# Attention scores of two head groups at a time on opposite partition halves, in a decoder-layer kernel

## The chip, the cores and the metric

One Trainium2 chip, all 8 cores, each running the same program on its own 4 of the 32 batches. The metric is the device time of the slowest core, in microseconds (us). Engines: PE is TensorE, DVE is VectorE, ACT is ScalarE, POOL is GpSimd, SP is SyncE.

## The reference

One decoder layer over x of 32 x 128 x 256, with 16 heads of 16: self-attention with a causal mask, cross-attention onto a context of 32 x 128 x 256 with a bias matrix `side` per batch and a key mask, and an FFN whose weights are made ternary and whose rows are rounded to 8 bits.

```
x = x + attn(layernorm(x)) @ Wo1.T
    s = q @ k.T / 4, causal;  softmax(s) @ v              per head
x = x + xattn(layernorm(x), ctx) @ Wo2.T + bo
    kp = ctx @ Wk.T + bk;  vp = kp @ Wv.T + bv            v comes from k
    s = q @ kp.T + side + key mask;  softmax(s) @ vp      per head
x = x + bitlinear(silu(bitlinear(xn, w_gate)) * bitlinear(xn, w_up), w_down)
    bitlinear(a, w): round(a * 127 / max|a|), w rounded to -1, 0, 1 by mean|w|
```

## The kernel before

A core works on 8 units: units 0 to 3 are the self-attention of its 4 batches, units 4 to 7 their cross-attention. A unit has 16 heads, handled in 4 groups of 4 (`HG`, `NG`); the scores of a group fill one PSUM bank, 128 x 512.

Each unit's scores are computed twice. The plain ones (`scores(u, g)`, queries on the partitions) go to `s_bank[g % 2]`; DVE takes the negated row maximum of each head (`row_max`, L940), and `split_max` makes two bf16 parts of it (`nm`). PE turns the maxima (`turn_max`, L418), ACT copies them to `nm_t` (`maxima`, L711). Then `turned_scores(u, g)` computes the scores with the keys on the partitions into `st_bank[g % 2]`, adds the negated maxima by matmuls of `head_rows` with `nm_t` (L438), and ACT takes the exponential twice (`exps`: `p_hi` in f16 at L716, `p_full` in f32 at L718). POOL subtracts them (`rests`, L1244, 128 x 512), and `weighted_values(u, g)` multiplies both parts with v, 12 matmuls of 17 columns per group (L460 to L462).

Queries and keys are held in f16 parts, stacked on 64 partitions (`stack_of`): heads 0 to 7 on partitions 0 to 63, heads 8 to 15 on partitions 64 to 127. So a score matmul of one head contracts over 64 partitions. Each group has four of them: L406 for the plain ones, L442 for the turned ones. The mask or bias is one matmul of 512 columns with an identity over 128 partitions: L412 (causal, bf16) or L409 (`pos_n`, 4-byte) for the plain ones; L435 (causal) or L430 and L432 (`pos_hi`, `pos_lo`) for the turned ones. L438 contracts over 32 partitions. In the trace, 64\*128, 32\*128 and 128\*128 behind a matmul's names are these partitions and the columns of the weights.

The order of the work is written out by hand for each engine, as one `step(t)` for t = 0 to 6 and a `last_steps()`. Step t does the turned scores of unit t, the plain ones of unit t + 1, weighted values of units t - 1 and t, the normalisation, turn and output projection (`turn_y`, `project`, L470 and L479) of unit t - 1, and what follows unit t - 2: the queries of the cross-attention (`turn_query_rows` L488, `cross_queries` L505, `pick_queries` L377) or the FFN (`turn_ffn_rows` L525, `gate_up` L545). Semaphores tie the engines together: `max_done` counts row maxima, `mt_ready` the copies of turned maxima, `exp_done` the groups exponentiated, `pl_done` the groups subtracted. `scores(u, g)` waits until the group two before it has been reduced, `turned_scores(u, g)` until the group two before it has been exponentiated.

ACT makes the FFN weights ternary in pieces between its other work: `weight_size` (L742) and `round_weight` (L748), placed by the tables `SIZE_AFTER` and `ROUND_AFTER` with key (step, group), and DVE clips them (`ternary_weight`, by `CLIP_AFTER`). `SUMS_STEP` says in which step PE sums the sizes (L501).

Of the kernel before, what the change touches and what calls it, by code (L numbers as in the profile page):

```python
# [66 lines left out]
SIZE_AFTER = {(1, 0): ((0, 0),), (1, 3): ((0, 1), (1, 0), (1, 1)), (4, 2): ((2, 0),), (4, 3): ((2, 1),)}  # L67
ROUND_AFTER = {(2, 3): (0, 0), (3, 0): (0, 1), (3, 1): (1, 0), (3, 2): (1, 1), (6, 0): (2, 0), (6, 1): (2, 1)}
# [5 lines left out]
SUMS_STEP = {2: (0, 1), 5: (2,)}  # L74
# [7 lines left out]
def is_self(u):  # L82
    return 0 <= u < B
# [29 lines left out]
def build(nc, a):  # L113
    with ExitStack() as ctx:
# [18 lines left out]
        head_bits = sb("head_bits", [2 * H, H * P], U16)  # L133
# [43 lines left out]
        nm_t = [sb(f"nm_t{j}", [2 * H, T], BF16) for j in range(2)]  # L177
# [25 lines left out]
        filler_set, const_set, ones_set, bias_scaled, ident_ready = sem("filler_set"), sem("const_set"), sem("ones_set"), sem("bias_scaled"), sem("ident_ready")  # L203
# [72 lines left out]
        def _(sp):  # L276
# [22 lines left out]
            sp.dma_start(head_bits[:, :], a["head_bits"]).then_inc(masks_in, 16)  # L299
# [36 lines left out]
        def _(pe):  # L336
# [47 lines left out]
            def scores(u, g):  # L384

                out = s_bank[g % 2]
                wait(pe, max_done, u * NG + g - 1)  # L390
                if g == 0:
# [7 lines left out]
                    else:  # L399
                        pe.wait_ge(pick_act, 2 * (u + 1))  # L400
                        pe.wait_ge(pick_dve, 2 * (u + 1))
                        if u == 0:
                            pe.wait_ge(masks_in, 48)
                for j in range(HG):
                    hd = g * HG + j
                    nc.tensor.matmul(out[:, j * T:(j + 1) * T], stack_of(u, 0, hd), stack_of(u, 1, hd), start=(j == 0),  # L406
                                     stop=False, skip_group_check=True)
                if is_cross(u):
                    last = nc.tensor.matmul(out[:, :], ident_r[:, :], over_heads(pos_n[:, u % B, :]),  # L409
                                            start=False, stop=True, skip_group_check=True)  # L410
                else:
                    last = nc.tensor.matmul(out[:, :], ident_bf, over_heads(causal[:, 0, :]),  # L412
                                            start=False, stop=True, skip_group_check=True)
                last.then_inc(s_ready, 1)
# [6 lines left out]
            def turned_scores(u, g):  # L421

                out = st_bank[g % 2]
                wait(pe, exp_done, u * NG + g - 1)
                if g == 0:
                    pe.wait_ge(mt_ready, u + 1)
                    if is_cross(u):
                        pe.wait_ge(post_lo, 1)
                if is_cross(u):
                    nc.tensor.matmul(out[:, :], ident_r[:, :], over_heads(pos_hi[:, u % B, :]),  # L430
                                     start=True, stop=False, skip_group_check=True)
                    nc.tensor.matmul(out[:, :], ident_r[:, :], over_heads(pos_lo[:, u % B, :]),  # L432
                                     start=False, stop=False, skip_group_check=True)
                else:
                    nc.tensor.matmul(out[:, :], ident_bf, over_heads(causal[:, 1, :]),  # L435
                                     start=True, stop=False, skip_group_check=True)
                for j in range(HG):
                    nc.tensor.matmul(out[:, j * T:(j + 1) * T], head_rows[:, g * HG + j, :], nm_t[u % 2][:, :],  # L438
                                     start=False, stop=False, skip_group_check=True)
# [134 lines left out]
            def step(t):  # L574
# [18 lines left out]
                if prev:  # L593
                    weighted_values(t - 1, 3)
# [811 lines left out]
```

## Time and profile before

| | us |
|---|---|
| Median of 2 runs (lowest, highest) | 153.15 (152.57, 153.74) |
| The profiled execution, its own time | 153.6 |
| Its span on the slowest core, 5 | 151.8 |
| Spans of the 8 cores | 149.5 to 151.8 |
| PE, DVE, ACT, POOL busy on core 5 | 139.1, 102.3, 93.8, 75.4 |

The page shows one execution on the slowest core. A row of the timeline gives the start, the time from the first start to the last end of the merged instructions, the engine, the line, and in brackets the idle time before with what ended it. Matmuls are pipelined, so the time from one row's start to the next row's start says what a row costs PE, and the duration beside it is longer. PEclk is the granted clock of PE as a share of full speed.

### The profile page before, as it was taken

To read this page: it belongs to the slowest core of one execution; us is meant where nothing else is said; L and a number is where in the kernel's file an instruction comes from. 1 tells how busy PE (TensorE), PEld (TensorE's weight loads), DVE (VectorE), ACT (ScalarE), POOL (GpSimd) and SP (SyncE) were. 2 spreads that over 40 slices of the span, in tenths; PEclk is the share of its full clock that TensorE was granted. 3 is DMA by queue.
4 is the path that set the end of the run, shared out by engine and by line. 5 is a ranking of instruction groups with operands and counts; after the bars stand their busy time and mean duration, and the time that the engine had idled before them with its cause. 6 is when DMAs were issued, how large, how long until landed. Compare 5 with 4: busy or idle time off the path is not lost.

```text
span 151.8 us, 3454 instructions; the slowest of 8 cores (149.5 to 151.8 us)
## 1 busy us (share of the span) xinstructions
PE 139.1 (92%) x1365; PEld 96.5 (64%) x1365; DVE 102.3 (67%) x244; ACT 93.8 (62%) x181; POOL 75.4 (50%) x83
## 2 busy tenths in 40 slices
PE   6438999999999999999999999999999999778982
PEld 2126778775657696867677677786666657444651
DVE  2396197865659756358839937546874899989862
ACT  2213836426588686559895377455677486889960
POOL 1153884104476863708538556372533976715330
PEclk9955699999999999789999999999999999999999
DMA  3998988810004395000000810000000000000112
GB/s 107 222 270 253 236 185 249 292 66 6 0 0 137 77 138 73 0 0 4 2 0 4 241 40 0 0 4 0 0 2 4 0 0 4 0 0 2 39 35 69
DMA packets 8656, 10.49 MB, mean 69 GB/s; under 512 B 1312, under 2 KB 7456, under 8 KB 8512
## 3 DMA queue, kind: packets, MB, share of 16 engines
q1 hardware_dynamic: 7680, 9.41, 23.6%
q10 hardware_dynamic: 960, 0.85, 2.2%
q8 instruction: 11, 0.18, 0.5%
q14 instruction: 5, 0.04, 0.1%
HBM read 9.21 MB, written 1.05 MB: 68 GB/s over the span
## 4 chain that ended last, share of the span: by engine, by line
PE 72%; DVE 8%; SPq 7%; DMA 5%; ACT 5%; issue 2%; DVEq 0%; ACTq 0%
PE bank L377 7%; PE bank L442 7%; PE bank L438 7%; PE bank L406 7%; DMA nan_col<-in_mask_t 5%; PE bank L479 5%; PE bank L409 5%; PE bank L412 3%; PE bank L505 3%; PE bank L366 3%; PE bank L430 3%; PE bank L545 3%; PE bank L432 2%; PE bank L435 2%; PE bank L460 2%
## 5 line engine op out<-in xcount | busy, mean ns | idle before, releaser
L1244 POOL TENSOR_TENSOR p_lo<-p_full,p_hi 128x512 f16<-128x512 f32 x32 | 37.4, 1171 | 45.2 <-ACT p_full L718 45.2
L716 ACT ACTIVATE p_hi<-bank 128x512 f16<-128x512 f32 x32 | 19.1, 597 | 23.2 <-PE bank L442 23.0
L940 DVE TENSOR_REDUCE neg_max<-bank 128x4 f32<-128x512 f32 x32 | 21.6, 687 | 15.2 <-PE bank L409 9.1
L718 ACT ACTIVATE p_full<-bank 128x512 f32<-128x512 f32 x32 | 19.0, 593 | 0.0
L438 PEld LDWEIGHTS bank<-nm_t,head_bits 32*128 32x128 bf16 x128 | 7.1, 93 | 11.4 <-issue 11.4
L438 PE MATMUL bank<-nm_t,head_bits 32*128 32x128 bf16 x128 | 12.5, 217 | 0.0
L479 PE MATMUL bank<-wo,yt 128*128 128x256 f32 x32 | 9.0, 404 | 1.0 <-ACT yt L722 1.0
L1289 POOL TENSOR_TENSOR c<-c,gate 128x512 f32<-128x512 f32 x5 | 6.5, 1318 | 5.5 <-DVE gate L1017 5.5
L339 PE MATMUL bank<-filler 128*128 128x512 bf16 x25 | 7.9, 450 | 1.5 <-DVE filler L1182 1.5
L377 PE MATMUL bank<-q_parts,pick 128*128 128x128 f16 x128 | 8.5, 219 | 0.2 <-DVE q_parts L1213 0.2
L409 PE MATMUL bank<-pos_n,ident_r 128*128 128x512 f32 x16 | 8.0, 501 | 0.0
L377 PEld LDWEIGHTS bank<-q_parts,pick 128*128 128x128 f16 x128 | 7.3, 98 | 0.9 <-issue 0.4
L894 ACT CAST stack_self<-bank 128x512 f16<-128x512 f32 x8 | 4.7, 590 | 4.1 <-PE bank L377 4.0
L1174 DVE CAST stack_self<-bank 128x512 f16<-128x512 f32 x8 | 5.5, 686 | 2.3 <-PE bank L377 2.3
L430 PE MATMUL bank<-pos_hi,ident_r 128*128 128x512 f32 x16 | 6.9, 432 | 0.0
L479 PEld LDWEIGHTS bank<-wo,yt 128*128 128x128 f32 x32 | 5.4, 189 | 2.2 <-ACT yt L722 1.2
L460 PE MATMUL bank<-v_self,p_hi 128*128 128x17 f16 x64 | 6.5, 173 | 0.0
L772 ACT ACTIVATE tanh<-bank,gate_scale 128x512 f32<-128x512 f32 x8 | 5.5, 690 | 1.6 <-PE bank L545 1.2
L406 PE MATMUL bank<-stack_self 64*128 64x128 f16 x64 | 6.5, 223 | 0.0
L347 PE MATMUL bank<-ident,h 128*128 128x128 f32 x8 | 2.2, 431 | 4.6 <-DVE h L1200 4.6
L461 PE MATMUL bank<-v_self,p_hi 128*128 128x17 f16 x64 | 6.4, 171 | 0.0
L412 PE MATMUL bank<-causal_bits,ident_bits 128*128 128x512 bf16 x16 | 6.4, 398 | 0.0
(188 smaller groups left out, 389.3 us busy)
## 6 DMA issues: line engine op xcount, KB each, us to landing
ffn_b<-in_up SPq DMA_DIRECT2D x1, 1024.0 KB, 11.4
w_raw<-in_gate SPq DMA_DIRECT2D x1, 1024.0 KB, 12.1
stack_cross<-parts_k SPq DMA_DIRECT2D x8, 128.0 KB, 5.1
w_raw<-in_down SPq DMA_DIRECT2D x1, 1024.0 KB, 6.7
x<-in_x SPq DMA_DIRECT2D x2, 256.0 KB, 5.1
ctx_t<-in_ctx_t SPq DMA_DIRECT2D x1, 512.0 KB, 10.1
pick<-in_pick SPq DMA_DIRECT2D x1, 512.0 KB, 12.5
wo<-in_wo SPq DMA_DIRECT2D x2, 256.0 KB, 6.7
```

The lines of the kernel that those rows point to most:

```text
L377: last = nc.tensor.matmul(banks[k][:, j * T:(j + 1) * T], pick[:, which, j, s, :], src[:, s, k, :], start=(s == 0), stop=(s == 1))
L406: nc.tensor.matmul(out[:, j * T:(j + 1) * T], stack_of(u, 0, hd), stack_of(u, 1, hd), start=(j == 0), stop=False, skip_group_check=True)
L409: last = nc.tensor.matmul(out[:, :], ident_r[:, :], over_heads(pos_n[:, u % B, :]), start=False, stop=True, skip_group_check=True)
L412: last = nc.tensor.matmul(out[:, :], ident_bf, over_heads(causal[:, 0, :]), start=False, stop=True, skip_group_check=True)
L430: nc.tensor.matmul(out[:, :], ident_r[:, :], over_heads(pos_hi[:, u % B, :]), start=True, stop=False, skip_group_check=True)
L438: nc.tensor.matmul(out[:, j * T:(j + 1) * T], head_rows[:, g * HG + j, :], nm_t[u % 2][:, :], start=False, stop=False, skip_group_check=True)
L442: last = nc.tensor.matmul(out[:, j * T:(j + 1) * T], stack_of(u, 1, hd), stack_of(u, 0, hd), start=False, stop=(j == HG - 1), skip_group_c ...
L479: last = nc.tensor.matmul(w_bank[:, D:2 * D], yt[:, k, :], w[:, k, :], start=(k == 0), stop=(k == KT - 1))
L716: nc.scalar.activation(p_hi[:, g * HG:(g + 1) * HG, :], rows, ACT.Exp)
L718: nc.scalar.activation(p_full[g % 2][:, :, :], rows, ACT.Exp).then_inc(exp_done, 1)
L940: nc.vector.tensor_reduce(neg_max[:, g * HG:(g + 1) * HG], s_bank[g % 2][:, :].rearrange("p (h t) -> p h t", t=T), AXX, ALU.max, negate=Tr ...
L1244: nc.gpsimd.tensor_tensor(p_lo[:, g * HG:(g + 1) * HG, :], p_full[g % 2][:, :, :], p_hi[:, g * HG:(g + 1) * HG, :], ALU.subtract).then_inc ...
```

## The change

A call now handles two groups. `GROUP_AT = (0, 2, 1, 3)` pairs group 0 with group 2 and group 1 with group 3, so that the two groups of a call lie on opposite partition halves. `plain_scores(u, pair)` writes the masks or biases of both banks first, then eight head matmuls that alternate between the two halves and the two banks. `turned_scores(u, pair)` writes masks or biases and the maxima of both banks, then eight head matmuls in the same alternation. Each waits for both groups of the pair before. `head_bits` and `nm_t` are widened from 32 to 128 partitions, the added ones set to zero by six memsets of DVE at the program's start (`ROW_PARTS`), so that the maxima's matmul contracts over 128 partitions. The order of a step changes on PE, ACT and DVE, and the pieces of the ternary weights are placed anew.

```diff
-SIZE_AFTER = {(1, 0): ((0, 0),), (1, 3): ((0, 1), (1, 0), (1, 1)), (4, 2): ((2, 0),), (4, 3): ((2, 1),)}
+SIZE_AFTER = {(1, 1): ((0, 0),), (1, 3): ((0, 1),), (2, 1): ((1, 0),), (2, 3): ((1, 1),), (4, 3): ((2, 0), (2, 1))}
...
-SUMS_STEP = {2: (0, 1), 5: (2,)}
+GROUP_AT = (0, 2, 1, 3)
+ROW_PARTS = ((2 * H, 4 * H), (4 * H, 8 * H))
+SUMS_STEP = {2: (0,), 3: (1,), 5: (2,)}
...
-            def scores(u, g):
-                out = s_bank[g % 2]
-                wait(pe, max_done, u * NG + g - 1)
+            def plain_scores(u, pair):
+                wait(pe, max_done, u * NG + 2 * pair)
...
+                for out in s_bank:
+                    if is_cross(u):
+                        nc.tensor.matmul(out[:, :], ident_r[:, :], over_heads(pos_n[:, u % B, :]),
+                                         start=True, stop=False, skip_group_check=True)
...
                 for j in range(HG):
+                    for side, out in enumerate(s_bank):
+                        hd = GROUP_AT[2 * pair + side] * HG + j
+                        ins = nc.tensor.matmul(out[:, j * T:(j + 1) * T], stack_of(u, 0, hd), stack_of(u, 1, hd),
+                                               start=False, stop=(j == HG - 1), skip_group_check=True)
+                        if j == HG - 1:
+                            ins.then_inc(s_ready, 1)
...
-            def turned_scores(u, g):
-                out = st_bank[g % 2]
-                wait(pe, exp_done, u * NG + g - 1)
+            def turned_scores(u, pair):
+                wait(pe, exp_done, u * NG + 2 * pair)
...
             def step(t):
                 turned_scores(t, 0)
-                scores(t + 1, 0)
+                plain_scores(t + 1, 0)
                 if prev:
                     weighted_values(t - 1, 2)
-                scores(t + 1, 1)
-                turned_scores(t, 1)
+                    weighted_values(t - 1, 3)
...
-                if prev:
-                    weighted_values(t - 1, 3)
-                scores(t + 1, 2)
-                turned_scores(t, 2)
+                plain_scores(t + 1, 1)
...
                     turn_y(t - 1)
-                weighted_values(t, 0)
-                scores(t + 1, 3)
-                turned_scores(t, 3)
+                turned_scores(t, 1)
...
-                turn_max(t + 1)
                 if is_self(post):
                     pick_queries(post)
+                turn_max(t + 1)
+                weighted_values(t, 0)
                 weighted_values(t, 1)
...
             def step(t):
                 exps(t, 0)
-                weight_work(t, 0)
                 exps(t, 1)
...
+                if t == 2:
+                    cross_value_lead(0)
                 if is_self(post):
                     query_leads(post, SUMS_STEP.get(t, ()))
...
+                if prev:
+                    turned_y(t - 1)
+                weight_work(t, 1)
+                exps(t, 2)
                 exps(t, 3)
...
+                if t == 2:
+                    cross_value_lead(1)
                 if is_self(post):
                     stacked_queries(post)
+                maxima(t + 1)
...
+            for first, end in ROW_PARTS:
+                nc.vector.memset(head_bits[first:end, :], 0).then_inc(rows_set, 1)
+                for j in range(2):
+                    nc.vector.memset(nm_t[j][first:end, :], 0.0).then_inc(rows_set, 1)
```

PE, the start of step 4, before: the turned scores of unit 4's group 0 and the plain ones of unit 5's group 0. A name ahead of the arrow is written, those behind it are read.

```order
L430 MATMUL bank<-pos_hi,ident_r 128x512 [waits post_lo,mt_ready,exp_done]
L432 MATMUL bank<-pos_lo,ident_r 128x512
L438 MATMUL bank<-nm_t,head_bits 128x128 x4
L442 MATMUL bank<-stack_cross 128x128 x4
L406 MATMUL bank<-stack_cross 128x128 [waits q2s_dve,q2s_act,posn_ready,k2_in,ident_ready,mt_ready,max_done]
L406 MATMUL bank<-stack_cross 128x128 x3
L409 MATMUL bank<-pos_n,ident_r 128x512
```

The same place now, with two groups in each block:

```order
L435 MATMUL bank<-pos_hi,ident_r 128x512 [waits post_lo,mt_ready,exp_done]
L437 MATMUL bank<-pos_lo,ident_r 128x512
L443 MATMUL bank<-nm_t,head_bits 128x128 x4
L435 MATMUL bank<-pos_hi,ident_r 128x512
L437 MATMUL bank<-pos_lo,ident_r 128x512
L443 MATMUL bank<-nm_t,head_bits 128x128 x4
L448 MATMUL bank<-stack_cross 128x128 x8
L404 MATMUL bank<-pos_n,ident_r 128x512 [waits q2s_dve,q2s_act,posn_ready,k2_in,ident_ready,mt_ready,max_done]
L404 MATMUL bank<-pos_n,ident_r 128x512
L412 MATMUL bank<-stack_cross 128x128 x8
```

The head matmuls on 64 partitions stand in runs of eight, and between them everything is on 128 partitions. PE, the middle of step 4, before: from the turn of the query rows (behind it stand the weighted values of group 3) the third plain and turned groups follow, here from the third plain group on.

```order
L406 MATMUL bank<-stack_cross 128x128 [waits max_done]
L406 MATMUL bank<-stack_cross 128x128 x3
L409 MATMUL bank<-pos_n,ident_r 128x512
L430 MATMUL bank<-pos_hi,ident_r 128x512 [waits exp_done]
L432 MATMUL bank<-pos_lo,ident_r 128x512
L438 MATMUL bank<-nm_t,head_bits 128x128 x4
L442 MATMUL bank<-stack_cross 128x128 x4
L505 MATMUL bank<-q_rows_t,wq 128x128 [waits q2s_dve,qrt_ready]
L505 MATMUL bank<-q_rows_t,wq 128x128 x3
L470 MATMUL bank<-ident,y 128x128 [waits x_done,y_ready]
```

And now, from the turn of the query rows on:

```order
L495 MATMUL bank<-ident,q_rows 128x128 [waits q2s_act,qr_ready]
L495 MATMUL bank<-ident,q_rows 128x128
L404 MATMUL bank<-pos_n,ident_r 128x512 [waits max_done]
L404 MATMUL bank<-pos_n,ident_r 128x512
L412 MATMUL bank<-stack_cross 128x128 x8
L512 MATMUL bank<-q_rows_t,wq 128x128 [waits q2s_dve,qrt_ready]
L512 MATMUL bank<-q_rows_t,wq 128x128 x3
L477 MATMUL bank<-ident,y 128x128 [waits x_done,y_ready]
L477 MATMUL bank<-ident,y 128x128
L435 MATMUL bank<-pos_hi,ident_r 128x512 [waits exp_done]
```

The second pair of plain groups stands behind the first with weighted values and the turn between them; the turned ones of the second pair come last, after the queries and the turn of y. ACT, the second half of step 2, before:

```order
L716 ACTIVATE p_hi<-bank 128x512 [waits st_ready]
L718 ACTIVATE p_full<-bank 128x512 [waits pl_done]
L722 COPY yt<-bank 128x256 [waits yt_ps]
L735 ACTIVATE q_parts<-bank,bias_q 128x128 [waits mean_done,q2_ps,misc_in]
L735 ACTIVATE q_parts<-bank,bias_q 128x128
L716 ACTIVATE p_hi<-bank 128x512 [waits st_ready]
L718 ACTIVATE p_full<-bank 128x512 [waits pl_done]
L711 COPY nm_t<-bank 32x128 [waits mt_ps]
L758 CAST stack_cross<-bank 128x4x128 [waits q2s_ps]
```

And now (v_cross is `cross_value_lead(1)`, t_up a weight piece):

```order
L721 COPY yt<-bank 128x256 [waits yt_ps]
L741 ACTIVATE t_up,sizes<-ffn_b 128x1024 [waits in_up]
L715 ACTIVATE p_hi<-bank 128x512 [waits st_ready]
L717 ACTIVATE p_full<-bank 128x512 [waits pl_done]
L715 ACTIVATE p_hi<-bank 128x512 [waits st_ready]
L717 ACTIVATE p_full<-bank 128x512 [waits pl_done]
L806 CAST v_cross<-h 128x32x16 [waits v2_full]
L757 CAST stack_cross<-bank 128x4x128 [waits q2s_ps]
L709 COPY nm_t<-bank 32x128 [waits mt_ps]
```

The last two groups' exponentials stand together, and the copy of the maxima comes behind two casts.

## Rows read from the trace of the kernel before

**Rows 1.** The chain of waits by engine, from the page.

```profile
PE 72%; DVE 8%; SPq 7%; DMA 5%; ACT 5%; issue 2%; DVEq 0%; ACTq 0%
```

**Rows 2.** Spans and mean granted clock of two cores.

```profile
core 1: 151.1 us, clock 0.966
...
core 5: 151.8 us, clock 0.953
```

**Rows 3.** Timeline of PE in step 4: a plain and a turned group.

```profile
85.89 0.39 PE L406 MATMUL bank<-stack_cross 64*128 64x128 f16 x4
86.21 0.50 PE L409 MATMUL bank<-pos_n,ident_r 128*128 128x512 f32 x1
86.55 0.39 PE L430 MATMUL bank<-pos_hi,ident_r 128*128 128x512 f32 x1
86.78 0.40 PE L432 MATMUL bank<-pos_lo,ident_r 128*128 128x512 f32 x1
87.11 0.39 PE L438 MATMUL bank<-nm_t,head_bits 32*128 32x128 bf16 x4
87.43 0.40 PE L442 MATMUL bank<-stack_cross 64*128 64x128 f16 x4
87.76 1.16 PE L505 MATMUL bank<-q_rows_t,wq 128*128 128x128 f32 x8
```

**Rows 4.** Timeline of PE in step 1: L406 right behind L442.

```profile
43.50 0.39 PE L442 MATMUL bank<-stack_self 64*128 64x128 f16 x4
43.73 0.38 PE L406 MATMUL bank<-stack_self 64*128 64x128 f16 x4
```

**Rows 5.** PE in step 1: start and end of a plain and a turned group.

```profile
44.66 0.39 PE L406 MATMUL bank<-stack_self 64*128 64x128 f16 x4
...
46.17 1.07 PE L377 MATMUL bank<-q_parts,pick 128*128 128x128 f16 x16
```

**Rows 6.** PE, weighted values of one group: first and last of 12 matmuls.

```profile
88.97 0.17 PE L460 MATMUL bank<-v_cross,p_hi 128*128 128x17 f16 x1
...
89.25 0.17 PE L462 MATMUL bank<-v_cross,p_lo 128*128 128x17 f16 x1
```

**Rows 7.** Timeline of DVE in step 6: two reductions back to back.

```profile
109.30 1.28 DVE L940 TENSOR_REDUCE neg_max<-bank 128x4 f32<-128x512 f32 x2
```

**Rows 8.** Timeline of DVE in step 1: the last of the cross keys' parts.

```profile
45.93 0.69 DVE L1161 TENSOR_TENSOR k_parts<-ctx_t,k_parts 128x512 f16<-128x512 f32 x1
```

**Rows 9.** Timeline of DVE in step 6: the first of the FFN rows.

```profile
107.56 0.41 DVE L975 TENSOR_SCALAR f_rows<-x,row_mv,row_rstd 128x256 f32<-128x256 f32 x1 [0.32 <-POOL row_rstd L1251]
```

**Rows 10.** Timeline of ACT, POOL, PE: from the last group's exponentials to gate_up(1, 1).

```profile
125.42 0.60 ACT L716 ACTIVATE p_hi<-bank 128x512 f16<-128x512 f32 x1
125.91 0.59 ACT L718 ACTIVATE p_full<-bank 128x512 f32<-128x512 f32 x1
...
126.58 1.16 POOL L1244 TENSOR_TENSOR p_lo<-p_full,p_hi 128x512 f16<-128x512 f32 x1 [0.45 <-ACT p_full L718]
...
128.32 0.59 PE L545 MATMUL bank<-t_gate,hq_t 128*128 128x512 bf16 x2
```

**Rows 11.** Timeline of ACT: a copy of the maxima and a weight piece.

```profile
42.47 0.25 ACT L711 COPY nm_t<-bank 32x128 bf16<-32x128 bf16 x1 [0.66 <-PE bank L418]
...
74.47 1.17 ACT L748 ACTIVATE ffn_b<-ffn_b,inv_size 128x1024 f32<-128x1024 f32 x1
```

**Rows 12.** Timeline of DVE at the start: memsets and statistics of x.

```profile
0.92 0.48 DVE L1182 MEMSET filler<- 128x512 bf16 x1 [0.92 <-PEq L1399]
1.57 0.11 DVE L1184 MEMSET v_self<- 128x64 f16 x1 [0.17 <-issue]
...
5.00 0.76 DVE L1191 BATCH_NORM_STATS2 stats<-x 128x6 f32<-128x256 f32 x2 [2.48 <-DMA x<-in_x]
...
7.30 0.75 DVE L1191 BATCH_NORM_STATS2 stats<-x 128x6 f32<-128x256 f32 x2 [1.06 <-DMA x<-in_x]
```

**Rows 13.** Window, busy us of PE, PEld, DVE, ACT, POOL; PEclk, DMA, GB/s.

```profile
60.00:68.00 8.00, 8.00 (x73) 5.80 (x71) 3.57 (x15) 4.70 (x11) 2.99 (x3) 0.79 0.00 0
```

More of the change, by code:

```diff
@@ L176, in build @@
         neg_max, nm = sb("neg_max", [P, H], F32), sb("nm", [P, 2, H], BF16)
-        nm_t = [sb(f"nm_t{j}", [2 * H, T], BF16) for j in range(2)]
+        nm_t = [sb(f"nm_t{j}", [P, T], BF16) for j in range(2)]
         p_hi, p_lo = sb("p_hi", [P, H, T], F16), sb("p_lo", [P, H, T], F16)
@@ L437, in turned_scores @@
-                for j in range(HG):
-                    nc.tensor.matmul(out[:, j * T:(j + 1) * T], head_rows[:, g * HG + j, :], nm_t[u % 2][:, :],
-                                     start=False, stop=False, skip_group_check=True)
-                for j in range(HG):
-                    hd = g * HG + j
-                    last = nc.tensor.matmul(out[:, j * T:(j + 1) * T], stack_of(u, 1, hd), stack_of(u, 0, hd),
-                                            start=False, stop=(j == HG - 1), skip_group_check=True)
@@ L444, in turned_scores @@
-                last.then_inc(st_ready, 1)
+                for side, out in enumerate(st_bank):
+                    if is_cross(u):
+                        nc.tensor.matmul(out[:, :], ident_r[:, :], over_heads(pos_hi[:, u % B, :]),
+                                         start=True, stop=False, skip_group_check=True)
+                        nc.tensor.matmul(out[:, :], ident_r[:, :], over_heads(pos_lo[:, u % B, :]),
+                                         start=False, stop=False, skip_group_check=True)
+                    else:
+                        nc.tensor.matmul(out[:, :], ident_bf, over_heads(causal[:, 1, :]),
+                                         start=True, stop=False, skip_group_check=True)
+                    for j in range(HG):
+                        nc.tensor.matmul(out[:, j * T:(j + 1) * T], head_rows[:, GROUP_AT[2 * pair + side] * HG + j, :],
+                                         nm_t[u % 2][:, :], start=False, stop=False, skip_group_check=True)
@@ L446, in weighted_values @@
+                for j in range(HG):
+                    for side, out in enumerate(st_bank):
+                        hd = GROUP_AT[2 * pair + side] * HG + j
+                        ins = nc.tensor.matmul(out[:, j * T:(j + 1) * T], stack_of(u, 1, hd), stack_of(u, 0, hd),
+                                               start=False, stop=(j == HG - 1), skip_group_check=True)
+                        if j == HG - 1:
+                            ins.then_inc(st_ready, 1)
             def weighted_values(u, g):
@@ L710, in maxima @@
                 act.wait_ge(mt_ps, u + 1)
-                nc.scalar.copy(nm_t[u % 2][:, :], max_turned[0:2 * H, 0:T]).then_inc(mt_ready, 1)
+                nc.scalar.copy(nm_t[u % 2][0:2 * H, :], max_turned[0:2 * H, 0:T]).then_inc(mt_ready, 1)
             def exps(u, g):
@@ L715, in exps @@
                 rows = st_bank[g % 2][:, :].rearrange("p (h t) -> p h t", t=T)
-                nc.scalar.activation(p_hi[:, g * HG:(g + 1) * HG, :], rows, ACT.Exp)
+                first = GROUP_AT[g] * HG
+                nc.scalar.activation(p_hi[:, first:first + HG, :], rows, ACT.Exp)
                 wait(act, pl_done, u * NG + g - 1)
```

75 lines of the change are left out of this document (26 added, 49 removed).

## The prediction

> **What bounds the kernel now.** I read the chain of waits first [rows 1]: TensorE (PE) holds 72% of it, no other engine over 8%. PE's timeline shows why: through the steps its matmuls stand start to start, and the other engines wait for it. So PE's own length counts here, and afterwards every place where the new order makes PE wait. The slowest core is core 5, whose clock fell once more than the others' [rows 2]. The profiled execution took 153.6 us, 1.8 more than its span; the median shown is 153.15. A measurement can tell about 2%: under 150.1 is faster, over 156.2 slower.
>
> **What PE pays for one group of heads** [rows 3], starts against starts, in a cross unit. Four L406 matmuls (64 partitions) take 0.32. Where L406 follows L442, both on 64 partitions, four take 0.23 [rows 4]: so some 0.055 each, and 0.10 for going back to 128 partitions. L409 takes 0.34, while L430 takes 0.23 for the same columns: 0.11 is its 4-byte weight load, which nothing covers behind a switch. L432 0.33 (with a switch), L438 0.32 (with one), L442 0.33 (with one). Sum 1.87 per group, 7.48 per unit. In a self unit the same stretch takes 1.51 [rows 5], with its rounding 6.08 per unit.
>
> **What it pays after the change.** I call two groups' turned scores T and two groups' plain scores P. The eight stack matmuls alternate between partitions 0 to 63 and 64 to 127 and write two banks. No row here shows two such matmuls together, so the price is bounded: eight in 0.44 if they don't overlap, 0.22 if each pair runs as one. The floor of an instruction doesn't forbid 0.22: 12 weighted-value matmuls, each with a weight load of its own, start within 0.28 us, 25 ns apart [rows 6], and eight of those are 0.20. I take 0.22, because the four of one half already take just this and a half leaves the other rows of the array free. The nm_t matmuls now contract over 128 partitions in place of 32; I leave them at 0.055, as the columns set the price, not the rows (L438 with 32 and L442 with 64 cost alike).
> T, cross: 0.10 + 0.46 + 0.22 + 0.10 + 0.46 + 0.22, a switch 0.10, stack 0.22, switch 0.10 = 1.98. P, cross: 0.10 + 0.46 + 0.10 + 0.22 + 0.10 = 0.98. Self: T 1.30, P 0.86. A cross unit costs 2 x 2.96 = 5.92 (-1.56), a self unit 4.32 (-1.76). Four of each: **-13.3 us** of PE work, of which 7.0 are the overlap (32 blocks of 0.22) and the rest mostly switches.
>
> The Trainium skill (TensorE: Matmul & The Clock Gate, Measured speedup vs the span model) reports 3.07 times from four row tiles, not four. By that share of the ideal, an estimate, a pair would give 1.54, eight matmuls 0.29, and the total would be 2.2 us longer; no row here shows it.
>
> **New waits of PE for the maxima.** P of the second two groups writes the banks that VectorE (DVE) reads for the first two, and now waits for both. The last stack matmul of P is issued about 0.73 after P's start (self) and lands 0.23 later; then two reductions, 1.27 [rows 7]: the banks are free 2.3 after P's start, 2.4 in a cross unit. Before the next P, PE has the rest of P (0.86 to 0.98 in all), 24 weighted-value matmuls (0.62) and the turn of the query rows (0.3): 1.8 to 1.9. It stands still 0.53. The same happens before step 0 and in steps 0, 2, 3, 4, 5 (in two of them a pick of 0.9 is the only cover): 6 x 0.53 = 3.2. In step 1 DVE first splits the cross keys: it ends at 46.6 [rows 8], 2.9 after PE's first plain group of the step [rows 4], and that starts 0.87 after the step (L435 and L438 with a switch each, L442 without), so 3.8 after the step began, so the two reductions end 5.1 after that start, when PE has only 3.7 of work: 1.5. In step 6 the FFN rows stand ahead of the reductions [rows 9], 1.74 us from their first row to the reductions [rows 7, 9], behind POOL's rstd, which comes late itself: 0.8. Sum **+5.5**. Before, the same wait named one group only, with another group's work between.
>
> **New waits at a step's end.** Both last exponentials of a unit now follow T of the second two groups at once. From T's start, ScalarE (ACT) begins after 1.41 (self; 2.09 cross), runs four 512-column activations at 0.49 [rows 10], the copy of the stack 0.49 and the maxima 0.25 [rows 11]; only then can the next T start, at 4.2 (4.8). PE has T 1.30 (1.98), project 1.06, pick 0.91, turn 0.16 and weighted values 0.61: 4.0 (4.7). So 0.1 in steps 4 and 5. A weight piece of 1.15 [rows 11] now stands ahead of these exponentials: 0.7 late in step 2, plus 0.5 for cross_value_lead(1); 0.55 in step 3. Step 1 loses 0.3 at the pick of unit 3, step 6 0.75 (no pick covers it). Step 0 gains 0.25, because weighted values move under a wait that was there. Sum **+3.0**.
>
> **The end.** T of unit 7's second two groups must wait for the first two's exponentials: 0.4. Then the last two exponentials, round_rows and POOL's subtraction of 1.16 lie in a row: from the last exponentials' start to gate_up(1, 1) is 2.9 us now [rows 10], 4.1 then. With 0.2 for y_ready in step 6: **+1.8**. Behind it nothing changes.
>
> **The start.** Six more memsets on DVE. From 512 elements in 0.48, 64 in 0.11 and gaps of 0.17 [rows 12] they cost two of 0.9 and four of 0.11 with gaps, 3.3 us, and end near 5.8 instead of 2.5. x lands at 5.0, so the first pair's statistics are 0.8 late, but DVE idled 1.06 before the second pair at 7.30, and h waits for that: nothing. If a memset took twice this, the start would slip by about 1 us. The order of the weight pieces otherwise costs nothing: every piece ends a step ahead of its user.
>
> **Sum:** -13.3 + 5.5 + 3.0 + 1.8 = -3.0 us. 153.6 - 3.0 = **150.6 us**, if the slowest core again has one stretch at low clock.
>
> **The clock.** Core 5's granted clock is 0.79 over 60 to 68 us [rows 13], the mean of full and half speed (2.4 and 1.2 GHz): 8 x 0.21 = 1.7 us lost. Before the fall PE ran query-row turns, weighted values and tiny sums matmuls. The other cores did the same work without it; core 1 is the longest of them at 151.1 [rows 2]. Without such a fall the change would end at 151.1 - 3.0 + 1.8 = 149.9.
>
> **Rivals.**
> 1. The waits come out shorter. I placed each wait by adding rows, and several engines have slack; with 2 us less of the 10.3 us of waits and no fall of the clock on the slowest core, about 148.4. For it: PE waited nowhere in these steps before. Against: every wait above is a chain of named instructions.
> 2. The clock falls more often. After the change PE stands still 0.5 to 1.5 us twice a step, beside weighted values and turns, which is the company in which it fell before. One more fall on the slowest core costs 1.7: 152.3; two, 154.0. For: the fall of core 5 [rows 13]. Against: seven cores kept full speed through the same work [rows 2].
> 3. Pairs overlap half: +3.5, 154.1.
> 4. They don't overlap at all, as two weight loads and two streams still pass one after the other: 32 x 0.22 = 7.0 us come back, all of it on the path, since T and P lie ahead of the waits. 150.6 + 7.0 = 157.6, slower than before. It decides from about 0.39 us for eight matmuls (32 x 0.17 = 5.6 us over my sum).
>
> **How the numbers follow.** My forecast with 149.4 to 152.0 has 0.50; rival 1 0.20, rival 2 0.17, rival 3 0.07, rival 4 0.06. Under 150.1: rival 1 and 0.15 of my own case, 0.35. Over 156.2: rival 4, 0.06. The rest, 0.59, is within 2%. The range reaches from rival 1 to one low stretch too many and half overlap, which both lie near its top: 148.0 to 154.0.
>
> **What would show it.** Eight stack matmuls starting within 0.22 us (0.44 refutes me). The blocks T and P at 1.98 and 0.98. PE idle about 0.5 us ahead of each second P, released by the maxima, 1.5 in step 1. PE idle at step ends behind ACT's copy of nm_t, longest in step 2. DVE's second pair of statistics at 7.3 us as before. The granted clock of each core at full outside the start, save one stretch. I would be wrong if PE stood still much less or more than 10 us over the steps, or if the clock changed on many cores.

## The result, and the profile after

The changed kernel takes 155.01 us median beside 153.53 us of the kernel before on the same chips; the ratio is 1.0107, with a 95% interval of 1.0078 to 1.0136. It is slower by about 1.65 us. 150.6 had been predicted, 3 us faster, with a range up to 154.0. Medians here and below are of all executions, ratios only of those in which neither die fell behind at a low clock. The spans and granted clocks of three cores, to be read beside [rows 2]:

```profile
core 0: 150.4 us, clock 0.966
...
core 5: 152.3 us, clock 0.955
...
core 7: 153.3 us, clock 0.954
```

First what came as priced. PE's timeline in step 4 on core 7, the turned pair T and the plain pair P, against [rows 3]:

```profile
82.64 0.47 PE L435 MATMUL bank<-pos_hi,ident_r 128*128 128x512 f32 x1 [0.72 <-ACT p_full L717]
...
84.28 0.40 PE L448 MATMUL bank<-stack_cross 64*128 64x128 f16 x8
84.61 0.73 PE L404 MATMUL bank<-pos_n,ident_r 128*128 128x512 f32 x2
85.27 0.40 PE L412 MATMUL bank<-stack_cross 64*128 64x128 f16 x8
85.60 0.18 PE L467 MATMUL bank<-v_self,p_hi 128*128 128x17 f16 x1
```

From the start of L448 to the next line's is 0.33, of which 0.10 is the switch between 64 and 128 partitions: eight stack matmuls in 0.23. T takes 1.97, P 0.99 (predicted 1.98 and 0.98).

Then where the time went. The distance from one step's first T to the next one's, from the starts on PE's timeline, on core 1 before and core 0 after (neither has a low clock in these stretches); under them the stops of PE that the timeline of core 0 names, and those predicted:

```
step                 0      1      2      3      4      5      6    last, to gate_up(1, 1)
before            9.69  13.60  11.47  11.59  12.55  13.00  11.84   9.82
after             8.22  14.69  11.52  12.71  12.86  11.81  11.98  10.55
stops of PE       0.38   2.65   1.60   2.26   1.68   0.41   1.80   0.73
stops predicted   0.28   1.80   1.73   1.08   0.63   0.63   1.75
```

Without its stops, PE's work in steps 0 to 6 fell by 10.7 us (11.8 by the prediction's prices, without unit 0's plain groups and unit 7's turned ones). Of the 1.1 that is missing, 0.46 is one row of step 3 on core 0: the sum of the up weight's sizes, which the kernel before took together with the gate's in step 2.

```profile
71.68 0.61 PE L508 MATMUL bank<-sizes,ones 128*128 128x1 f32 x4
72.14 1.14 PE L512 MATMUL bank<-q_rows_t,wq 128*128 128x128 f32 x8
```

Part of the rest is the end of a row ahead of a stop, which nothing covers: the turn of the query rows takes 0.42 there and took 0.27 before. The stops are 10.8 us where 7.9 were foreseen; all of that excess lies in steps 1, 3 and 4. In the kernel before, PE stops nowhere there.

Step 1 on core 0: VectorE (DVE), POOL and PE.

```profile
41.21 0.95 DVE L1157 CAST k_parts<-ctx_t 128x512 f16<-128x512 f32 x1 [2.05 <-ACT ctx_t L884]
42.19 1.65 DVE L1158 TENSOR_TENSOR k_parts<-ctx_t,k_parts 128x512 f16<-128x512 f32 x1
43.76 0.41 DVE L1157 CAST k_parts<-ctx_t 128x512 f16<-128x512 f32 x1
44.21 1.62 DVE L1158 TENSOR_TENSOR k_parts<-ctx_t,k_parts 128x512 f16<-128x512 f32 x1
45.75 1.28 DVE L938 TENSOR_REDUCE neg_max<-bank 128x4 f32<-128x512 f32 x2
...
41.90 1.38 POOL L1273 TENSOR_TENSOR ht_lo<-ctx_t,ht_hi 128x512 fp32r<-128x512 f32 x1
44.12 2.71 POOL L1246 TENSOR_TENSOR p_lo<-p_full,p_hi 128x512 f16<-128x512 f32 x2 [0.84 <-ACT p_full L717]
...
47.08 0.60 PE L407 MATMUL bank<-causal_bits,ident_bits 128*128 128x512 bf16 x2 [2.50 <-DVE neg_max L938]
```

Before, both of these subtractions of DVE (there L1161) took 0.69 and one cast stood beside POOL, on core 1:

```profile
44.20 0.43 DVE L1160 CAST k_parts<-ctx_t 128x512 f16<-128x512 f32 x1 [1.63 <-ACT ctx_t L887]
44.66 0.69 DVE L1161 TENSOR_TENSOR k_parts<-ctx_t,k_parts 128x512 f16<-128x512 f32 x1
45.44 1.33 DVE L1160 CAST k_parts<-ctx_t 128x512 f16<-128x512 f32 x1
```

Here each subtraction starts inside one of POOL's, and the first ends at 43.84, 0.56 after POOL's at 43.28. The split begins 0.47 after the step's first T in both kernels; it took 3.3 us before and takes 4.6 now. The reductions start at 45.75, 2.8 after P of the first pair by PE's timeline, and PE stands still for 2.50.

Step 3 on core 0: DVE, ACT, POOL and PE.

```profile
70.55 1.08 DVE L1074 TENSOR_SCALAR t_gate<-w_raw 128x1024 bf16<-128x1024 f32 x1
71.67 1.27 DVE L1075 TENSOR_SCALAR t_gate<-t_gate 128x1024 bf16<-128x1024 bf16 x1
...
73.33 0.42 DVE L953 TENSOR_TENSOR y<-bank,l_inv 128x256 f32<-128x256 f32 x1
73.68 1.28 DVE L938 TENSOR_REDUCE neg_max<-bank 128x4 f32<-128x512 f32 x2
74.87 0.15 DVE L1057 TENSOR_SCALAR mean_size<-bank 128x1 f32<-128x1 f32 x1
...
75.12 0.63 ACT L734 ACTIVATE q_parts<-bank,bias_q 128x128 f16<-128x128 f32 x2 [4.06 <-DVE mean_size L1057]
75.63 0.37 ACT L721 COPY yt<-bank 128x256 f32<-128x256 f32 x1
...
69.93 2.72 POOL L1246 TENSOR_TENSOR p_lo<-p_full,p_hi 128x512 f16<-128x512 f32 x2 [0.91 <-ACT p_full L717]
...
73.81 0.44 PE L477 MATMUL bank<-ident,y 128*128 128x128 f32 x2 [0.53 <-DVE y L953]
76.06 1.13 PE L486 MATMUL bank<-wo,yt 128*128 128x256 f32 x4 [0.60 <-ACT yt L721]
```

The two clips (L1074, L1075) stand ahead of normalise and take 2.35 beside POOL's pair. In the kernel before they stood at the same place of DVE's order but ran while POOL was idle, in 1.1, on core 1:

```profile
72.26 0.68 DVE L1076 TENSOR_SCALAR t_gate<-w_raw 128x1024 bf16<-128x1024 f32 x1
72.98 0.43 DVE L1077 TENSOR_SCALAR t_gate<-t_gate 128x1024 bf16<-128x1024 bf16 x1
```

From the step's first T to DVE's product for y (L953, before L955) it is now 6.38 us, before 5.01; PE would be ready to turn y after 6.33, before after 6.92. So most of the stop for y comes from slower clips, and the rest from a shorter PE. The mean of the up weight, new in this step, stands behind y and both reductions, and ACT's q_parts waits for it, with yt and the last exponentials queued behind: PE's stop for yt, and the 0.72 for p_full ahead of the next T (above, on core 7), follow.

The windows of core 0 and core 7 after the stop of 2.50 (busy us of PE, PEld, DVE, ACT, POOL; granted clock; DMA share; GB/s). Core 0:

```profile
44.00:48.00 4.00, 1.50 (x22) 0.80 (x19) 3.90 (x8) 1.50 (x4) 3.88 (x3) 1.00 0.35 106
48.00:52.00 4.00, 4.00 (x59) 3.09 (x57) 3.11 (x7) 3.58 (x8) 1.17 (x2) 1.00 0.58 117
```

Core 7:

```profile
44.00:48.00 4.00, 1.50 (x26) 1.09 (x24) 3.90 (x8) 2.05 (x5) 3.32 (x3) 0.86 0.20 65
48.00:52.00 4.00, 4.00 (x30) 2.20 (x28) 2.64 (x6) 1.42 (x3) 0.61 (x1) 0.50 0.72 174
52.00:56.00 4.00, 4.00 (x51) 3.54 (x50) 1.72 (x4) 3.54 (x7) 2.27 (x2) 0.78 0.99 135
```

Core 7 runs at 1.2 GHz right behind the stop. By the distances between ACT's copies of nm_t (L709), step 1 takes 11.77 us on cores 0 and 1, 12.9 on cores 2 to 6, 14.1 on core 7: 2.33 us of low clock on the slowest core. Before, cores 0 and 5 had such a fall, in step 2, for 1.6 over two steps [rows 13]; the prediction counted core 5 alone.

### The profile page after: what moved, and what is told of

Same layout as the page of the kernel before. It is cut to its first block and busy times, and to the rows that moved or that the text cites. A ratio compares the mean times of both kernels' runs of the same rounds, so it can differ in the third digit from the quotient of the medians.

```text
span 153.3 us, 3470 instructions; the slowest of 8 cores (150.4 to 153.3 us)
## 1 busy us (share of the span) xinstructions
PE 128.4 (84%) x1369; PEld 87.9 (57%) x1369; DVE 109.4 (71%) x250; ACT 90.7 (59%) x181; POOL 76.5 (50%) x83
## 5 line engine op out<-in xcount | busy, mean ns | idle before, releaser
L1246 POOL TENSOR_TENSOR p_lo<-p_full,p_hi 128x512 f16<-128x512 f32 x32 | 38.4, 1218 | 46.8 <-ACT p_full L717 46.8
L938 DVE TENSOR_REDUCE neg_max<-bank 128x4 f32<-128x512 f32 x32 | 20.5, 683 | 5.6 <-PE bank L412 5.6
L443 PE MATMUL bank<-nm_t,head_bits 128*128 128x128 bf16 x128 | 13.0, 226 | 0.0
L443 PEld LDWEIGHTS bank<-nm_t,head_bits 128*128 128x128 bf16 x128 | 9.0, 101 | 6.7 <-issue 4.9
L734 ACT ACTIVATE q_parts<-bank,bias_q 128x128 f16<-128x128 f32 x8 | 2.5, 364 | 11.5 <-DVE mean_size L1057 9.1
L435 PE MATMUL bank<-pos_hi,ident_r 128*128 128x512 f32 x16 | 7.7, 479 | 1.1 <-ACT p_full L717 1.1
L407 PE MATMUL bank<-causal_bits,ident_bits 128*128 128x512 bf16 x16 | 5.3, 414 | 3.7 <-DVE neg_max L938 3.7
L404 PE MATMUL bank<-pos_n,ident_r 128*128 128x512 f32 x16 | 5.9, 447 | 2.1 <-DVE neg_max L938 2.1
L440 PE MATMUL bank<-causal_bits,ident_bits 128*128 128x512 bf16 x16 | 6.6, 412 | 1.2 <-ACT nm_t L709 1.2
L437 PE MATMUL bank<-pos_lo,ident_r 128*128 128x512 f32 x16 | 6.3, 394 | 0.0
L1015 DVE SCALAR_TENSOR_TENSOR gate<-tanh,bank 128x512 f32<-128x512 f32 x8 | 5.5, 683 | 0.7 <-ACT tanh L771 0.5
```

The source lines that it names most:

```text
L443: nc.tensor.matmul(out[:, j * T:(j + 1) * T], head_rows[:, GROUP_AT[2 * pair + side] * HG + j, :], nm_t[u % 2][:, :], start=False, stop=Fa ...
L938: nc.vector.tensor_reduce(neg_max[:, first:first + HG], s_bank[g % 2][:, :].rearrange("p (h t) -> p h t", t=T), AXX, ALU.max, negate=True) ...
L1015: link(dve, nc.vector.scalar_tensor_tensor(out=gate[j][:, :], in0=tanh[j][:, :], scalar=1.0, in1=g[:, :], op0=ALU.add, op1=ALU.mult), g_do ...
L1246: nc.gpsimd.tensor_tensor(p_lo[:, first:first + HG, :], p_full[g % 2][:, :, :], p_hi[:, first:first + HG, :], ALU.subtract).then_inc(pl_do ...
```

## The experiments

Each is one edit of the changed kernel, which stands at 1.0107, unless its heading names several; ratios are to the kernel before, and differences between kernels are taken from them. The distances between the copies of nm_t, on a core without low clock in the step ("-" where no core was without):

```
step                       0      1      2      3      4      5      6
changed kernel          8.63  11.77  14.43  12.76  12.85  11.81  12.00
e2_clips                8.63  11.77  14.44  11.21  11.60  11.82  11.98
e3_same_half            9.40  12.06  15.04  12.74  13.15  12.58  12.28
e5_pool_later           8.63   9.88  14.43  12.76  12.85  11.81  12.00
e7_rows32               9.24  11.98  14.64  12.75  12.76  12.42  12.32
e8_sums                 8.63      -  13.78  11.03  12.84  11.80  11.98
e9_three                8.62   9.88  13.79  10.51  11.59  11.82  11.99
e10_three_half          9.40  10.17  14.46  11.12  12.13  12.58  12.29
e11_four                8.63   9.88  13.78  10.51  11.59  11.80  11.43
```

**e1_keys: VectorE's split of the cross keys moved.**

```diff
 split_max(t + 1)
 if t == 1:
+    cross_key_parts(range(KT))
     picked_rest(3, 1)
 ...
 if t == 0:
     turned_bias_lead()
-    cross_key_parts(range(KT))
```

> The changed kernel with VectorE's split of the cross keys (two casts and two subtractions, L1157 and L1158) moved from the end of step 0 to step 1, behind the split of the maxima. Theory A (the loss is a few waits, and the largest is this one): the first maxima of step 1 no longer stand behind the split, TensorE's stop of 2.50 us ahead of the second plain pair of step 1 falls to about 0.5 to 0.7, the distance from step 1's turned maxima to step 2's falls from 11.77 to about 10.5 us on an undisturbed core, and the half-speed stretch that six cores show right behind that stop (1.15 us, 2.33 on core 7) is gone or elsewhere. Time of the slowest core 151.5 to 153, ratio to the kernel before 0.985 to 1.00. Rival B (the clock falls somewhere else instead, as it does in the kernel before): the 1.2 us of the wait alone, 153.8, ratio 1.002. Rival C (the whole step is bound elsewhere, by the normalised rows or the projection behind them): within 0.3 us of the changed kernel.

Measured: 157.91 us, ratio 1.0204 (1.0114 to 1.0294). The copies of step 1 and 2 came to stand 9.1 us apart, but the next distance rose from 14.43 to 18.8, as the split now holds up picked_rest(3, 1) and with it the values' projection. PE on core 4:

```profile
52.69 0.47 PE L368 MATMUL bank<-wv_hi,ht_hi 128*128 128x256 f32 x2 [3.00 <-DVE stack_self L1171]
```

The stop had moved, not gone, and every core had a low clock behind it. None of the three forecasts held. Behind the split of the maxima the keys' split fell beside POOL's next pair (L1158 1.69, L1157 1.37 on this core), so its place counts by what POOL does there.

**e2_clips: two clips behind the split of the maxima.**

```diff
-clip_work(t, 1)
+if t > 4: clip_work(t, 1)
 ...
 split_max(t + 1)
+if t <= 4: clip_work(t, 1)
```

> The changed kernel with the two clips of a ternary half that stand ahead of normalise in steps 3 and 4 moved behind the split of the maxima. Theory A: TensorE's wait for y in step 3 (0.53) and step 4 (1.03) go, the distances between turned maxima fall from 14.43 to about 13.9 (step 2 to 3) and from 12.76 to about 11.8 us (step 3 to 4), on every core: 1.3 to 1.5 us less, 153.6 us, ratio 1.002. Rival C (behind the y the wait for the projection's turned rows or the exponentials ends last): 0.5 us less or nothing.

Measured: 153.14 us, ratio 0.9917 (0.9880 to 0.9955). Steps 3 and 4 lost 1.55 and 1.25 us, 2.8 together where the stops for y alone made 1.56, as the stop for yt went with them. DVE on core 6: away from POOL's pair the same clips take 1.1 instead of 2.35. The edit changes two things at once, what stands ahead of y and what runs beside POOL; it doesn't part them.

```profile
74.86 0.69 DVE L1074 TENSOR_SCALAR t_gate<-w_raw 128x1024 bf16<-128x1024 f32 x1
75.58 0.43 DVE L1075 TENSOR_SCALAR t_gate<-t_gate 128x1024 bf16<-128x1024 bf16 x1
```

**e3_same_half: no two matmuls on opposite halves.**

```diff
-GROUP_AT = (0, 2, 1, 3)
+GROUP_AT = (0, 1, 2, 3)
```

> The changed kernel with groups paired as 0+1 and 2+3, so that both groups of a pair lie on the same 64 partitions and no two of their matmuls can stand beside each other. Everything else, the order, the switches and the banks, is the same. Theory A (the overlap is worth the 7.0 us that the prediction counted, 32 pairs by 0.22, and TensorE's work is the path for most of it): 5 to 7 us slower than the changed kernel, 160 to 162 us, ratio 1.045 to 1.055; the eight stack matmuls take 0.54 with the switch where they take 0.32. Rival D (TensorE waits for the exponentials and maxima anyway, so the overlap was mostly hidden): at most 3 us slower, 156 to 158.

Measured: 161.52 us, ratio 1.0439 (1.0334 to 1.0544), 5 us over the changed kernel. PE on core 0:

```profile
81.98 0.62 PE L448 MATMUL bank<-stack_cross 64*128 64x128 f16 x8
82.53 0.73 PE L404 MATMUL bank<-pos_n,ident_r 128*128 128x512 f32 x2
```

0.55 in place of 0.33: the overlap is worth 0.22 a block. Over steps 0 to 6 that would be 6.2 us of 28 blocks, and 3.0 came (0.77 in steps 0 and 5, nothing in step 3). The rest of the 5 us is the head, the last stretch and one fall of the clock more on three cores. The total is theory A's, the steps are nearer to rival D: in the changed kernel half of the overlap doesn't reach the end. That stops of PE swallow it is tested by e10.

**e4_filler: PE not idle in step 1.**

```diff
+if t == 1: keep_clock(w_bank, 10)
 plain_scores(t + 1, 1)
```

> The changed kernel with ten filler matmuls of 512 columns (2.1 us at full clock) on TensorE in its stop of 2.5 us in step 1, into a bank that nothing reads then. They change no dependence; TensorE only is not idle there. Theory A (the low clock behind that stop is set off by it): no core shows a half-speed stretch in steps 1 and 2, the distance from step 1's turned maxima to step 2's is 11.8 us on all eight cores instead of 12.9 on five and 14.1 on one; the slowest core gains 1.2 to 2.3 us, 153 to 153.8 us, ratio 0.997 to 1.002. Rival E (the low clock comes from something else, and falls there all the same): no change, 155.

Measured: 153.67 us, ratio 0.9974 (0.9927 to 1.0021), step 1 at 11.77 us on all eight cores. Core 7:

```profile
48.00:52.00 4.00, 4.00 (x61) 3.10 (x61) 3.10 (x8) 3.68 (x8) 1.21 (x2) 1.00 0.66 123
```

The low clock comes from PE's idleness in the stop: by the ratios it is about 2 us of the time of the changed kernel.

**e5_pool_later: one POOL subtraction moved, DVE's order untouched.**

```diff
 if t == 1:
+    cross_key_rest(0)
     cross_key_rest(1)
 ...
-if t == 0:
-    cross_key_rest(0)
```

> The changed kernel with one instruction moved: POOL's subtraction for the first half of the cross keys (ht_lo, 1.38 us) from the end of step 0 to step 1, behind the first two rests. VectorE's split of the keys then starts while POOL stands still. Theory F (VectorE is slow beside POOL: L1157 took 0.95 and L1158 1.65 and 1.62 where they stand beside a POOL operation, 0.41 and 0.69 elsewhere): the four take 0.41, 0.69, 0.41, 0.69, the reductions of step 1 start at about 43.4 + (shift of the core) instead of 45.75, TensorE's stop of 2.50 falls to 0.1 to 0.4, step 1 shortens by about 2.2 us on an undisturbed core, and the half-speed stretches behind the stop go: 151.0 to 152.5 us, ratio 0.982 to 0.993. Rival G (the split is slow for a reason of its own, its operands or ScalarE beside it): the times stay at 0.95, 1.65, 1.62 and nothing changes, 155. Rival H (step 1 is then bound by the rests or the values behind ht_lo, which come 2.7 us later): step 1 gains under 1 us.

Measured: 153.14 us, ratio 0.9873 (0.9802 to 0.9943). DVE and PE on core 4:

```profile
42.21 0.69 DVE L1158 TENSOR_TENSOR k_parts<-ctx_t,k_parts 128x512 f16<-128x512 f32 x1
42.82 0.42 DVE L1157 CAST k_parts<-ctx_t 128x512 f16<-128x512 f32 x1
43.28 0.69 DVE L1158 TENSOR_TENSOR k_parts<-ctx_t,k_parts 128x512 f16<-128x512 f32 x1
43.88 1.28 DVE L938 TENSOR_REDUCE neg_max<-bank 128x4 f32<-128x512 f32 x2
...
45.22 0.60 PE L407 MATMUL bank<-causal_bits,ident_bits 128*128 128x512 bf16 x2 [0.61 <-DVE neg_max L938]
```

Only POOL's order changed, and both subtractions take 0.69: theory F. Step 1 fell by 1.89 and no core had a low clock in it. The stop is 0.61, 0.2 over the forecast; the first cast (0.94) still fell on the end of POOL's rests.

**e6_clips_pool: the edits of e2_clips and e5_pool_later.**

> Both edits: the two clips behind the split of the maxima (worth 2.8 us over steps 3 and 4 when made alone) and the POOL subtraction later. If the causes are separate they add: against the kernel before -2.8 from the clips, -2.2 from step 1's stop and the 1.2 to 2.3 us of the low clock behind it, 149 to 150 us, ratio 0.970 to 0.980. If the clock falls elsewhere instead, 151, ratio 0.985.

Measured: 149.07 us, ratio 0.9635 (0.9579 to 0.9691): 4.7% from the changed kernel, where the single edits gave 1.9% and 2.3%. Within the intervals they add; each step's distance is that of its own edit.

**e7_rows32: nm_t contracted over 32 partitions again.**

```diff
-head_rows[:, GROUP_AT[2 * pair + side] * HG + j, :], nm_t[u % 2][:, :],
+head_rows[0:2 * H, GROUP_AT[2 * pair + side] * HG + j, :], nm_t[u % 2][0:2 * H, :],
```

> The changed kernel with the matmuls of the turned maxima contracted over 32 partitions again (slices of the same tiles; the zeros stay but are not read). In a pair of turned groups TensorE then goes from 128 rows to 32 and back three times more. At 0.10 us a switch, 16 pairs: 4.8 us more TensorE work; what of it shows depends on the waits behind it: 3 to 4.5 us slower than the changed kernel, 158 to 159.5 us, ratio 1.030 to 1.040. Rival: the switch is hidden by the other bank's work when it is between matmuls of 128 columns or more, under 1 us.

Measured: 162.34 us, ratio 1.0478 (1.0393 to 1.0563), by the ratios 5.7 us over the changed kernel and above the forecast of 3 to 4.5. Spans and clocks of three cores:

```profile
core 3: 152.2 us, clock 0.977
core 4: 159.1 us, clock 0.920
...
core 7: 160.8 us, clock 0.896
```

On core 3 the steps grew by 1.9 in all: 0.61 where both T are exposed, which is the three switches (T 2.27 instead of 1.97). The rest is mostly low clock on six cores, in steps 1, 3 and 4. Why these matmuls bring it on was not tried.

**e8_sums: both sums in step 2 as before.**

```diff
-SIZE_AFTER = {(1, 1): ((0, 0),), (1, 3): ((0, 1),), (2, 1): ((1, 0),), (2, 3): ((1, 1),), (4, 3): ((2, 0), (2, 1))}
+SIZE_AFTER = {(1, 1): ((0, 0),), (1, 3): ((0, 1), (1, 0), (1, 1)), (4, 3): ((2, 0), (2, 1))}
-SUMS_STEP = {2: (0,), 3: (1,), 5: (2,)}
+SUMS_STEP = {2: (0, 1), 5: (2,)}
```

> The changed kernel with the sizes of the first two FFN weights measured and summed as in the kernel before (three pieces at the end of step 1, both sums in step 2). Theory A (step 3's losses are the clips, not the sum that now stands in it): 0.2 to 0.5 us gained in step 3, where VectorE's small operations for the second sum go, and step 2's wait for nm_t (1.19) falls by about 0.6 as one weight piece of 1.15 is no longer ahead of the last exponentials: in all 154 to 155 us. Rival: the three pieces at the end of step 1 hold up the first exponentials of step 2 and cost what the others gain: 155 to 156.

Measured: 152.69 us, ratio 0.9887 (0.9832 to 0.9942). By the ratios that is 3.4 us less than the changed kernel, of which the steps show 2.4. Step 2 gained 0.65 as expected, step 3 1.73, over three times what I gave it. Of the 1.73, 0.46 is PE's own work, the sum that step 3 no longer holds. ACT on core 4:

```profile
73.86 0.62 ACT L734 ACTIVATE q_parts<-bank,bias_q 128x128 f16<-128x128 f32 x2 [2.17 <-PE bank L512]
```

q_parts now waits for PE's own matmul, not for the mean, and what is queued behind it on ACT comes earlier. PE's stops for yt and ahead of the next T are gone. The clips are still ahead of y here (PE waits 0.59 for it), so in step 3 the sum is as much the cause as the clips.

**e9_three: the edits of e2_clips, e5_pool_later and e8_sums.**

> The two clips later, the POOL subtraction later, and both sums in step 2 again, together. The sums alone took step 2 from 14.43 to 13.78 and step 3 from 12.75 to 11.03 us, the clips alone step 3 to 11.20 and step 4 to 11.62. Theory J (in step 3 both hang on one chain: ScalarE waits for mean_size, which VectorE reaches only behind the clips, y and two reductions; either edit shortens it): they do not add in step 3, which falls to 10.8 to 11.1; step 2 gives 0.65. 148.0 to 148.7 us, ratio 0.958 to 0.964. Rival (independent losses of 1.55 and 1.72): step 3 at 9.5, 147, ratio 0.953.

Measured: 147.81 us, ratio 0.9626 (0.9572 to 0.9680). Step 3 is at 10.51, between the two forecasts and in neither: singly 1.55 and 1.73, together 2.25. The chain is partly common and partly two. This version beats the kernel before by 3.7% and the changed one by 4.8%.

**e10_three_half: e9_three with the GROUP_AT of e3_same_half.**

> The same with the groups of a pair on the same 64 partitions, so no overlap. In the changed kernel itself the same edit cost 3.0 us over steps 0 to 6 on an undisturbed core, where 28 pair blocks by 0.22 would be 6.2. Theory K (the overlap's other half fell into stops of TensorE that were there anyway): with fewer stops the edit costs more here, 4 to 6 us over these steps, and 5 to 7 on the whole: 153 to 155.5 us, ratio 0.995 to 1.01. Rival (the overlap is worth only half of its price whatever the waits): 3 us, 151 to 152.

Measured: 154.15 us, ratio 1.0029 (0.9985 to 1.0072), by the ratios 6.2 us over e9. Over steps 0 to 6 the edit costs 4.0 us where it cost 3.0 in the changed kernel, at the low end of theory K. With fewer stops more of the overlap reaches the end; 2.2 of the 6.2 us still don't, and nothing here shows why. The other 2 us of the whole are the head, the last stretch and a fall of the clock in step 5 on three cores.

**e11_four and e12_all_clips: the last clips, on top of e9.** In e11 the clip of step 6 stands at the step's end and the next one behind the residual; in e12 the first stands behind the split of the maxima and the second where it was.

```diff
 # e11
-CLIP_AFTER = {..., (6, 1): (2, 0)}
+CLIP_AFTER = {..., (6, 3): (2, 0)}
 def last_steps():
-    ternary_weight(2, 1)
     normalise(u - 1)
 ...
     residual(u - 1)
+    ternary_weight(2, 1)
     normalise(u)
 # e12
-if t > 4: clip_work(t, 1)
 ...
 split_max(t + 1)
-if t <= 4: clip_work(t, 1)
+clip_work(t, 1)
```

> The first kernel of this call with a third edit of the clips: the first half of the down weight's clip to the end of step 6 and the second behind the residual in the last steps. In step 6 TensorE waits 0.75 for y behind that clip, and 0.39 at its end for the exponentials. Theory A: step 6 falls from 11.98 to about 11.3; 147.5 us, ratio 0.954 to 0.960. Rival (FFN rows and their reduction chain hold y or the products behind it in any case, and the clip in the last steps delays the normalisation of the last unit): no gain, or 0.3 us lost at the end.

> The kernel with the clips later, the POOL subtraction later and both sums in step 2, in which now the clip of step 6 too stands behind the split of the maxima, while the clip of the last steps stays where it was. Moving both brought step 6 from 11.99 to 11.42 us and lost about 0.9 behind it. Theory A (the loss behind it was the clip in the last steps, which stood ahead of the last unit's normalisation): step 6 at 11.4 and nothing lost, 147.3 us, ratio 0.955 to 0.962. Rival (the gated half of step 6, now 1.1 us later, is what the end waits for): no gain, 147.8 to 148.5.

Measured: 149.10 us, ratio 0.9684 (0.9613 to 0.9755), and 148.78 us, ratio 0.9704 (0.9611 to 0.9797). Both are above their forecasts of 147.5 and 147.3. Step 6 fell to 11.43 in both, as expected. In e11 the span behind the last copy of nm_t grew by 1 us (35.4 against 34.4, core 1 of each), as PE now waits for the last unit's y, behind the moved clip:

```profile
122.41 0.44 PE L477 MATMUL bank<-ident,y 128*128 128x128 f32 x2 [1.04 <-DVE y L953]
```

In e12 that span did not grow, yet its time isn't below e9's. The intervals overlap: whether 0.56 us of step 6 reaches the end stays open.

## Why the prediction was wrong

**PE's price of the scores: right.** T, P and the eight matmuls came as priced, and e3 shows 0.22 a block and no more. 10.7 of the 11.8 us of work counted for steps 0 to 6 went; the sum matmuls of step 3 (0.46) were left out of the count. The Trainium skill (TensorE: Matmul & The Clock Gate, Measured speedup vs the span model) has 3.07 times for four row tiles, from which I had estimated 0.29 for the eight. This form takes 0.23; the measurement decides, and rivals 3 and 4 fall.

**The waits for the maxima: right in kind, the one of step 1 mis-sized.** Steps 0, 2, 3 and 5 show 0.38 to 0.41 for 0.53, steps 4 and 6 0.65 and 0.66. Step 1 was put at 1.5 and is 2.50. I took DVE's end of the split, 3.8 after the step began, from a row of before and let it stand; it came at 5.1. The exponentials of a pair, and with them POOL's subtractions, now come two in a row, and both of DVE's subtractions fell beside POOL. e5 shows this neighbour to be the cause, and worth more than the miss: 1.89, with a stop of 0.61, below even the 1.5, since the row of before held one slow cast itself. The Trainium skill (SBUF — State Buffer, Who interferes with whom) says that a VectorE instruction with two inputs in SBUF contends with a GpSimd instruction that reads SBUF, and that of a VectorE instruction in a two-port mode and a GpSimd one the later stands still for the whole of the other. The trace agrees, with either engine as the later one: L1158 1.65 for 0.69, POOL's pair 2.71 for 2.27.

**"The order of the weight pieces otherwise costs nothing; every piece ends a step ahead of its user": this is the step that failed worst.** I had asked when a piece's result is used, not what is queued behind it. e2 gives back 2.8 us in steps 3 and 4 for two clips, e8 2.4 us in steps 2 and 3 for the sums, together 4.1 us, of which 1.25 had been counted as weight pieces ahead of the exponentials. In the kernel before the clips stood at the same place in DVE's order, and PE never waited for y. Two things I didn't count: PE had a turned group more between the weighted values and turn_y (in step 3 it now gets there 0.59 sooner), and the clips ran without POOL beside them (y is now 1.37 later, 1.24 of it the clips). The second is the same oversight as in step 1.

**The step ends:** step 2's 1.19 for 1.2 was right, and e8 shows half of it to be the weight piece, as counted. Step 3's 0.72 for 0.55 fits in number only: e8 leaves that weight piece where it was and has no such stop, so the wait for the mean had made it. In step 6 1.14 (0.75 for y, 0.39 for the exponentials) stand beside 0.95. The last stretch grew by 0.73; 0.7 had been counted, 1.6 (the 1.8 holds 0.2 for step 6) less 0.9 for unit 7's cheaper T. The terms listed for the step ends add up to 2.75, not to the 3.0 that the sum used.

**The clock: rival 2, on top.** I kept one low stretch on the slowest core. It was gone from step 2, and in the profiled execution a costlier one came behind the stop of step 1 on six cores: 2.33 us on core 7. e4 removes it without touching a dependence, e5 by removing the stop. The prediction named the signs but gave this 0.17. Its argument against, that seven cores had kept full speed through the same work, was a misreading: core 0 had the fall too, step 2 taking 14.91 there and 14.92 on core 5, but 13.49 on the other six.

Sum, against 150.6: on an undisturbed core 2.9 more of stops in steps 0 to 6 and 1.1 less work gone, 0.15 less for the wait ahead of step 0 (0.38 for 0.53), 0.25 less for the sum of the step ends, nothing at the end, and some 0.7 of clock (2.33 for 1.6): 4.3, against the 4.4 between 150.6 and 155.0. The start cost nothing, as predicted.

## What to carry to other kernels

Where a change shortens the bound engine, list what stands ahead of each result in the queues of the helpers (VectorE's clips, ScalarE's wait for a mean), since pieces that were free under the old length are what PE waits for under the new one. Durations taken from a row hold only with the same neighbour: an operation of VectorE that falls beside one of POOL can take two or three times as long. A stop of PE costs itself and, on some cores, the clock behind it, so remove the longest one first.

## What the hardware showed unexpectedly

- Eight matmuls of 64 partitions by 128 columns on alternating halves started within 0.23 us, on one half within 0.45: the full factor of two, weight loads included.
- Clips of 1024 bf16 elements took 1.27 beside POOL and 0.43 alone, the subtraction 1.65 and 0.69, while the reductions from PSUM kept 1.28 for two in both cases.
- In one execution, after the same stop of 2.50 us, cores 0 and 1 kept 2.4 GHz, cores 2 to 6 lost 1.1 to 1.2 us and core 7 lost 2.3; ten filler matmuls in the stop left all eight at full speed in that step.
- The three extra switches between 128 and 32 rows cost 0.30 a turned pair, yet in the profiled execution six of eight cores of that kernel fell to a mean clock of 0.90 to 0.93.
